# An attention stage on eight cores: scores of four head groups in one burst, one PSUM bank less for transposed probabilities

## Chip, cores and metric

One Trainium2 chip, all 8 cores, each with 4 of 32 sequences. The metric is the device time of the slowest core, in microseconds.

## What is computed

A token mixer (a long convolution kernel built from complex exponentials) makes 128 token rows of width 1024 per sequence; a class token is put ahead of them. One transformer block follows: layer norm, attention with 32 query and 8 key heads of 32, rotary positions and a causal softmax, its output product, and a feed-forward product whose weight is a sum of four scaled sign matrices.

```
q = hidden @ wq.T ; k = hidden @ wk.T ; v = hidden @ wv.T      # 32, 8, 8 heads of 32
q, k = rope(q), rope(k) ; k, v repeated 4 times
scores = q k^T / sqrt(32), causal
out = softmax(scores) v ; h = h + out @ wo.T
h = h + layernorm(h) @ W_q.T
```

The reference also selects chunks of keys, but always keeps the first 128 positions and the latest 128; with 129 positions these are all that the causal mask keeps.

## The kernel before, in words

A prelude (the first 100 us) builds the token rows and the feed-forward weight. The function transformer does the rest. Every engine walks through one hand-written list of steps, SEQ, which schedule() returns; each takes the steps that concern it, in that order, and waits on semaphores. So the place of a step in the list is its place in the queue of every engine that has a part in it.

Attention goes by units: UNIT lists 8 pairs (sequence b, key block kb), each with 16 query heads, in four quarters j of four heads. A pass u of the loop in schedule(), with j from 0 to 3, holds steps of three units:

- ("sc", u, j): TensorE multiplies queries and keys of 32 rows each (L1340). For j = 0 and 2 it does two row groups r, alternating, into banks pS[0] and pS[1], four heads m each. VectorE adds the mask into pr (L1193) and takes the row extremes (top, L1197), one quarter per step.
- ("ex", u, j): ScalarE's four exps with row sums (L1086); behind the fourth quarter the class key's exp, ecls (L1092).
- ("t", u, j): TensorE transposes the quarter's probabilities into pT[j % 2] (L1351), ScalarE copies them to pt[j] (L1098). TensorE waits until the copy of two quarters before is done, ScalarE until the values product of the unit before is done.
- ("on", u), ("rb", u), ("a", u): reciprocals of the sums on VectorE (L1203, L1205), spread by GpSimd (L1027), transposed by TensorE into pR (L1359), copied by ScalarE into ob (L1068).
- ("pv", u): TensorE's values product into pO, four column groups (L1368). ("am", u): VectorE multiplies pO by ob (L1209). ("al", u) and ("tl", u): ScalarE writes the high half (L1075), VectorE the low half (L1181) of the attention rows.
- Filling, by the table fill: ("q", n), query products with their rotation on VectorE and GpSimd (L1148, L1149, L1038, L1041); ("o", panel, b, half), output products that wait until the unit (b, half) has its tl and are added to x by VectorE (L1236); ("oc", p), the class row's (L1313, L1241); ("y", tile, half), transposes of normalised rows (L1282, L1062, L1184) with ("ms", tile) and ("m", tile) ahead of them; ("split", n) on ScalarE (L1058) and ("low", n) on VectorE (L1170) or GpSimd (L1001, n from 9 on), which split a loaded weight panel in a high and a low part; ("sums", n) on GpSimd (L1016). SyncE loads panel n when low(n - 2) and sums(n - 2) have released its buffer.

Products of items go through PSUM banks that banks_of() deals out: four (pI and pT) outside the attention range, two (pI) in it, and the two key products have pS. PSUM has eight banks: pI 2, pS 2, pT 2, pO, pR.

The table fill puts split 8 at (0,3), low 8 at (1,0), q 7 at (1,1), oc 0 and sums 8 at (1,3), split 9 and oc 1 at (2,0), low 9 at (2,1), the first o product at (2,3), and from pass 3 on one o product in every quarter. The last pass (8) has split 10 and low 10 at (8,0).

Of the kernel before, what the change touches and what calls it, by code (L numbers as in the profile page):

```python
# [8 lines left out]
F32 = mybir.dt.float32  # L9
# [3 lines left out]
ACT = mybir.ActivationFunctionType  # L13
AX = mybir.AxisListType

P = 128
# [3 lines left out]
T = 128  # L20
# [4 lines left out]
HD = 32  # L25
# [55 lines left out]
def need(engine, semaphore, value):  # L81

    if value > 0:
        engine.wait_ge(semaphore, value)
# [642 lines left out]
def schedule():  # L727
# [34 lines left out]
    for u in range(UNITS + 1):  # L762
        for j in range(4):
            if u >= 2 and j == 0:
                s += [("pv", u - 2)]
            if u >= 1:
                s += [("t", u - 1, j)]
            quarter = 4 * u + j - 1
            if 0 <= quarter < 4 * UNITS:
                s += [("ex", quarter // 4, quarter % 4)]  # L770
            if u < UNITS and j % 2 == 0:
                s += [("sc", u, j), ("sc", u, j + 1)]
            if u >= 2 and j in (1, 2):
                s += [("am", u - 2), ("al", u - 2)] if j == 1 else [("tl", u - 2)]
            if u >= 1 and j == 1:
                s += [("on", u - 1), ("rb", u - 1)]
            if u >= 1 and j == 3:
                s += [("a", u - 1)]
            s += fill.get((u, j), [])
    last = UNITS - 1  # L780
    s += [("pv", last), ("am", last), ("al", last), ("o", 1, 3, 0), ("tl", last), ("m", 2), ("o", 2, 3, 0)]
    s += [("o", 3, 3, 0), ("f", 0, 0)]
# [8 lines left out]
def banks_of(seq):  # L791

    attention = range([step[0] for step in seq].index("sc"), len(seq) - [step[0] for step in seq][::-1].index("pv"))
    bank, before, latest, turn = {}, {}, {}, 0
    for i, step in enumerate(seq):
        if step[0] in ITEMS:
            if step[0] == "k":

                bank[step], before[step] = 4 + step[1], None
                continue  # L800
            turn = (turn + 1) % (2 if i in attention else 4)
            bank[step], before[step] = turn, latest.get(turn)
            latest[turn] = step
    return bank, before
# [16 lines left out]
def transformer(nc, mem, io):  # L821
# [15 lines left out]
    with ExitStack() as ctx:  # L837
# [42 lines left out]
        pI = [ctx.enter_context(nc.psum_tensor(f"pI{i}", [P, ROWS], F32)) for i in range(2)]  # L880
        pS = [ctx.enter_context(nc.psum_tensor(f"pS{j}", [P, 4 * T], F32)) for j in range(2)]
        pT = [ctx.enter_context(nc.psum_tensor(f"pT{j}", [P, 4 * T], F32)) for j in range(2)]
        pO = ctx.enter_context(nc.psum_tensor("pO", [P, 4 * T], F32))
        pR = ctx.enter_context(nc.psum_tensor("pR", [P, 4 * T], F32))
        item_banks = pI + pT + pS

# [158 lines left out]
        def _(act):  # L1045
            for step in SEQ:
# [13 lines left out]
                elif kind in ("x", "y"):  # L1060
                    act.wait_ge(item_ready, ITEM[step] + 1)
                    nc.scalar.activation(parts_of(step)[0], source_of(step), ACT.Copy).then_inc(high_ready, 1)  # L1062
                elif kind == "a":
                    u = step[1]
# [28 lines left out]
                elif kind == "t":  # L1093
                    _, u, j = step
                    act.wait_ge(pt_ready, 4 * u + j + 1)

                    need(act, pv_done, u)
                    nc.scalar.activation(pt[j][:], pT[j % 2][:], ACT.Copy).then_inc(pt_copied, 1)  # L1098

        @block.vector  # L1100
        def _(dve):
# [54 lines left out]
            for step in SEQ:  # L1156
# [28 lines left out]
                elif kind == "sc":  # L1185
# [3 lines left out]
                    if u >= 2:  # L1189

                        dve.wait_ge(pt_ready, 4 * (u - 2) + j + 1)
                    v = quarter_of(pr[par], j)
                    V_.tensor_tensor(v, four(pS[j % 2]), mask[:].unsqueeze(1).broadcast_to([P, 4, T]),  # L1193
                                     ALU.add).then_inc(masked, 1)
# [49 lines left out]
        def _(pe):  # L1244
# [75 lines left out]
            for step in SEQ:  # L1320
# [6 lines left out]
                elif kind == "sc":  # L1327
                    _, u, j = step
                    if j % 2 == 1:
                        continue  # L1330
                    b, kb = UNIT[u]
                    if j == 0:

                        pe.wait_ge(roped, ROPES["q", 4 * kb + 3] + 1)

                    need(pe, masked, 4 * u + j)
                    for m in range(4):
                        for r in range(2):
                            rows = slice(HD * (j + r), HD * (j + r + 1))
                            last = nc.tensor.matmul(pS[r][:, m * T:(m + 1) * T], QT[rows, 4 * kb + m, tile_cols(b)],  # L1340
                                                    KT[rows, kb, tile_cols(b)], start=True, stop=True)
                            if m == 3:
                                last.then_inc(scored, 1)
                elif kind == "t":
                    _, u, j = step
                    pe.wait_ge(exped, 4 * u + j + 1)

                    need(pe, pt_copied, 4 * u + j - 1)
                    for m in range(4):
                        c = (4 * j + m) * TZ  # L1350
                        last = nc.tensor.transpose(pT[j % 2][:, m * T:(m + 1) * T], pr[u % 2][:, c:c + T], ident[:])  # L1351
                    last.then_inc(pt_ready, 1)
                elif kind == "a":
                    u = step[1]
                    pe.wait_ge(spread, u + 1)

                    need(pe, spread_copied, u)
                    for m in range(4):
                        last = nc.tensor.transpose(pR[:, m * T:(m + 1) * T], recb[:, m * T:(m + 1) * T], ident[:])  # L1359
                    last.then_inc(spread_turned, 1)  # L1360
                elif kind == "pv":
# [3 lines left out]

                    need(pe, divided, u)
                    for j in range(4):
# [76 lines left out]
```

## Time and profile before

| | |
|---|---|
| median of 3 runs | 357.05 us (356.7 to 358.35) |
| profiled execution | 357.62 us, span of its slowest core 355.8 us |
| spans of the 8 cores | 350.5 to 355.8 us |
| PE, DVE, ACT, POOL busy | 79%, 62%, 46%, 44% of the span |
| L1340 scores, PE | 256 instructions, 269 to 373 ns |
| L1086 exps, ACT | 128, 392 ns; 9.2 us idle before them |
| L1351 transposes of probabilities, PE | 128, 269 to 477 ns |
| L1098 copies of them, ACT | 32, 590 ns; 31.5 us idle before them, for the transposes |
| L1193 masks, DVE | 32, 682 ns; 16.9 us idle before them, for the scores |
| L1181 low halves, DVE | 6.6 us of PE's waits end with them |

The profile is of one execution, on its slowest core, in microseconds from the first instruction. "Idle before" is the time that an engine stood still just ahead of an instruction, and the releaser is what ended it. Matmuls overlap, so the start of the next one tells more of their pace than their own duration. The clock column is the granted share of TensorE's full clock.

### The profile page before, as it was taken

The numbers are of one execution on the slowest core, as the hardware profiler recorded it, in microseconds if no ns is written. First come the engines' busy times: TensorE is split into PE (matmuls) and PEld (weight loads), VectorE is DVE, ScalarE is ACT, GpSimd is POOL, SyncE is SP. The second block draws the span as 40 slices with busy tenths as digits, with TensorE's granted clock in tenths as the row PEclk, the third lists the DMA queues.
The fourth block names the chain that finished last, engine by engine and source line by source line (L and its number), as shares of the span: only waits on it lengthen the run. The fifth ranks groups of instructions, "written<-read, shape, count | busy, mean of one in ns | idle before, by whom it ended". The sixth has DMA issues, their size and how long they took to land.

```text
span 355.8 us, 7645 instructions; the slowest of 8 cores (350.5 to 355.8 us)
## 1 busy us (share of the span) xinstructions
PE 281.1 (79%) x3084; PEld 250.5 (70%) x3084; DVE 219.3 (62%) x365; ACT 165.0 (46%) x446; POOL 156.2 (44%) x112
## 2 busy tenths in 40 slices
PE   0244509747499999999985889988898499989996
PEld 0244509736399998888863588775877489889996
DVE  0999938896972376539689285593968653841111
ACT  1878614559415022234589286674867622230000
POOL 2468998979510029559797500010010500914000
PEclk9975656998769999999999699998999889999999
DMA  6933981795460295200333300000000120411111
GB/s 175 356 123 125 373 321 26 258 262 140 138 252 0 97 325 189 101 0 2 119 118 120 111 10 3 0 2 0 2 2 2 15 105 0 135 46 46 46 44 46
DMA packets 17203, 37.66 MB, mean 106 GB/s; under 512 B 9840, under 2 KB 12432, under 8 KB 13840
## 3 DMA queue, kind: packets, MB, share of 16 engines
q1 hardware_dynamic: 15872, 28.76, 25.2%
q0 software_dynamic: 1152, 8.39, 6.8%
q8 instruction: 25, 0.41, 0.5%
q14 instruction: 10, 0.08, 0.1%
q10 hardware_dynamic: 144, 0.02, 0.0%
HBM read 24.57 MB, written 8.40 MB: 93 GB/s over the span
## 4 chain that ended last, share of the span: by engine, by line
PE 53%; DVE 10%; issue 4%; POOL 3%; ACT 2%; DVEq 0%; POOLq 0%; ACTq 0%
PE pI L1251 26%; PE pT L1251 12%; PE pS L1340 3%; DVE pr L1193 3%; PE pS L1251 3%; PE pO L1368 3%; PE pT L1351 2%; DVE tl L1181 2%; DVE xn L1138 2%; POOL wsum L1016 2%; DVE ecls L1203 1%; PE pT L1282 1%; PE pI L1313 1%; DVE x L1236 1%; DVE ob L1209 1%
## 5 line engine op out<-in xcount | busy, mean ns | idle before, releaser
L1086 ACT ACTIVATE pr<-pr,top 128x128 f32<-128x128 f32 x128 | 49.5, 392 | 9.2 <-DVE top L1197 9.2
L669 PE MATMUL pW<-pick,base 128*128 128x32 bf16 x768 | 21.4, 184 | 28.6 <-POOL pick L361 15.2
L669 PEld LDWEIGHTS pW<-pick,base 128*128 128x128 bf16 x768 | 20.7, 101 | 29.2 <-POOL pick L361 15.2
L1251 PE MATMUL pI<-w,th 128*128 128x256 f32 x176 | 34.8, 297 | 2.9 <-DVE x L1236 2.9
L1038 POOL TENSOR_TENSOR rs<-rs,rope 128x512 f32<-128x512 f32 x10 | 20.7, 2074 | 36.7 <-DVE KT L1153 27.1
L690 PE MATMUL pW<-work 128*64 128x64 f32 x512 | 21.2, 244 | 18.4 <-DVE work L649 9.9
L1236 DVE TENSOR_TENSOR x<-pI,x 128x256 f32<-128x256 f32 x36 | 14.8, 411 | 30.5 <-PE pI L1251 30.4
L1098 ACT ACTIVATE pt<-pT 128x512 f32<-128x512 f32 x32 | 18.9, 590 | 31.6 <-PE pT L1351 31.5
L690 PEld LDWEIGHTS pW<-work 128*64 128x64 f32 x512 | 19.3, 157 | 19.8 <-issue 14.7
L1193 DVE TENSOR_TENSOR pr<-pS,mask 128x512 f32<-128x512 f32 x32 | 21.8, 682 | 16.9 <-PE pS L1340 16.9
L1251 PE MATMUL pI<-wh,th 128*128 128x256 f32 x84 | 25.5, 304 | 8.4 <-DVE tl L1181 6.6
L1251 PEld LDWEIGHTS pI<-w,th 128*128 128x128 f32 x176 | 28.1, 197 | 3.7 <-DVE x L1236 3.1
L1251 PE MATMUL pI<-w,tl 128*128 128x256 f32 x88 | 25.5, 289 | 0.0
L1027 POOL COPY last_tokens<-rec 128x512 f32<-128x512 f32 x8 | 4.9, 612 | 45.0 <-DVE rec L1205 45.0
L1086 ACT ACTIVATION_READ_ACCUMULATOR pr<-pr,top 128x1 f32 x128 | 24.5, 191 | 0.0
L1251 PE MATMUL pI<-wh,tl 128*128 128x256 f32 x84 | 24.4, 290 | 0.0
L1251 PE MATMUL pI<-wl,th 128*128 128x256 f32 x84 | 24.4, 290 | 0.0
L1251 PEld LDWEIGHTS pI<-wh,th 128*128 128x128 f32 x84 | 16.5, 197 | 10.4 <-issue 7.2
L1197 DVE TENSOR_REDUCE top<-pr 128x4 f32<-128x516 f32 x32 | 22.1, 691 | 1.1
L1058 ACT ACTIVATE wh<-stage 128x2048 fp32r<-128x2048 f32 x6 | 11.4, 1918 | 21.2 <-PE pT L1251 12.2
L1058 ACT ACTIVATE w<-stage 128x2048 fp32r<-128x2048 f32 x5 | 9.6, 1914 | 25.1 <-DMA stage<-in_panels 25.1
L1351 PEld LDWEIGHTS pT<-ident,pr 128*128 128x128 f32 x128 | 15.0, 146 | 8.7 <-issue 8.2
(236 smaller groups left out, 867.3 us busy)
## 6 DMA issues: line engine op xcount, KB each, us to landing
stage<-in_panels SPq DMA_DIRECT2D x10, 1024.0 KB, 6.2
base<-in_bases POOLq DMA_DIRECT2D x8, 1024.0 KB, 9.9
wf<-wfs SPq DMA_DIRECT2D x4, 1024.0 KB, 8.1
stage<-wf SPq DMA_DIRECT2D x4, 1024.0 KB, 4.8
x<-x_tok SPq DMA_DIRECT2D x4, 512.0 KB, 9.3
out_tokens<-x SPq DMA_DIRECT2D x16, 128.0 KB, 1.9
x_tok<-xk SPq DMA_DIRECT2D x10, 128.0 KB, 3.0
wfs<-x_tok SPq DMA_DIRECT2D x2, 512.0 KB, 5.3
```

The costliest lines, as they stand in the source:

```text
L669: last = nc.tensor.matmul(pW[n % 2 if n < LATE else 1][:, i, OB * b:OB * (b + 1)], base[n % NBASE][:, b, P * i:P * (i + 1)], pick[:, NPART ...
L690: last = nc.tensor.matmul(pK[i % 2][64 * r:64 * r + NB * NA, q * NBT:(q + 1) * NBT], G[u][:, h * NB * NA:(h + 1) * NB * NA], b[u][:, h * N ...
L1038: nc.gpsimd.tensor_tensor(both(rs[r % 2][:]), both(rs[r % 2][:]), sin, ALU.mult).then_inc(sin_done, 1)
L1058: nc.scalar.activation(wh[place_of(n)].rearrange("p i n -> p (i n)"), stage[n % 2][:], ACT.Copy).then_inc(split_high, 1)
L1086: last = nc.scalar.activation(v, v, ACT.Exp, scale=-1.0, bias=top[par][:, 4 * j + m:4 * j + m + 1], accum_out=sums[par][:, 4 * j + m:4 * j ...
L1098: nc.scalar.activation(pt[j][:], pT[j % 2][:], ACT.Copy).then_inc(pt_copied, 1)
L1193: V_.tensor_tensor(v, four(pS[j % 2]), mask[:].unsqueeze(1).broadcast_to([P, 4, T]), ALU.add).then_inc(masked, 1)
L1197: V_.tensor_reduce(tops(top[par], j), with_zero(pr[par], j), AX.X, ALU.min).then_inc(top_ready, 1)
L1236: V_.tensor_tensor(res, bank[:, 0:PW], res, ALU.add).then_inc(item_taken, 1)
L1251: last = nc.tensor.matmul(out, lhs(a, i), rhs(b, i), start=(i == blocks.start and k == 0), stop=(i == blocks.stop - 1 and k == 2))
L1340: last = nc.tensor.matmul(pS[r][:, m * T:(m + 1) * T], QT[rows, 4 * kb + m, tile_cols(b)], KT[rows, kb, tile_cols(b)], start=True, stop=True)
L1351: last = nc.tensor.transpose(pT[j % 2][:, m * T:(m + 1) * T], pr[u % 2][:, c:c + T], ident[:])
```

## The change

It alters the PSUM banks and the list of steps:

- pS has four banks, pT one, and pR is the same bank as pO. The scores of all four row groups of a unit are issued in one burst at ("sc", u, 0), into four banks; TensorE does nothing at ("sc", u, 2). It waits once, until all masks of the unit before are done.
- TensorE's t waits for ScalarE's copy of the quarter before it, as they share the bank.
- The copy of the transposed reciprocals becomes a step of its own, "ac", in quarter 0 of the pass after; pv waits for it, and a waits until am of the unit before has read the shared bank.
- In quarter 0 of a pass the order is now ac, ex of the last quarter, t, pv, sc; it was pv, t, ex, sc. In the other quarters t stays ahead of ex.
- banks_of() deals from pI and pS, with two banks from ("q", 4) on.

```diff
@@ schedule
             if u >= 2 and j == 0:
-                s += [("pv", u - 2)]
-            if u >= 1:
+                s += [("ac", u - 2)]
+            if u >= 1 and j > 0:
                 s += [("t", u - 1, j)]
             quarter = 4 * u + j - 1
             if 0 <= quarter < 4 * UNITS:
                 s += [("ex", quarter // 4, quarter % 4)]
+            if u >= 1 and j == 0:
+                s += [("t", u - 1, j)]
+            if u >= 2 and j == 0:
+                s += [("pv", u - 2)]
             if u < UNITS and j % 2 == 0:
                 s += [("sc", u, j), ("sc", u, j + 1)]
...
-    s += [("pv", last), ("am", last), ...
+    s += [("ac", last), ("pv", last), ("am", last), ...
@@ banks_of
-    attention = range([step[0] for step in seq].index("sc"), ...
+    attention = range(seq.index(("q", 4)), ...
@@ transformer
-        pS = [... for j in range(2)]
-        pT = [... for j in range(2)]
+        pS = [... for j in range(4)]
+        pT = ...
-        pR = ...
-        item_banks = pI + pT + pS
+        pR = pO
+        item_banks = pI + pS
@@ ScalarE
-                elif kind == "a":
+                elif kind == "ac":
-                    nc.scalar.activation(pt[j][:], pT[j % 2][:], ACT.Copy).then_inc(pt_copied, 1)
+                    nc.scalar.activation(pt[j][:], pT[:], ACT.Copy).then_inc(pt_copied, 1)
@@ VectorE
-                    V_.tensor_tensor(v, four(pS[j % 2]), mask...
+                    V_.tensor_tensor(v, four(pS[j]), mask...
@@ TensorE, sc
-                    if j % 2 == 1:
+                    if j > 0:
                         continue
                     b, kb = UNIT[u]
-                    if j == 0:
-                        pe.wait_ge(roped, ROPES["q", 4 * kb + 3] + 1)
-                    need(pe, masked, 4 * u + j)
+                    pe.wait_ge(roped, ROPES["q", 4 * kb + 3] + 1)
+                    need(pe, masked, 4 * u)
                     for m in range(4):
-                        for r in range(2):
-                            rows = slice(HD * (j + r), HD * (j + r + 1))
+                        for r in range(4):
+                            rows = slice(HD * r, HD * (r + 1))
@@ TensorE, t
-                    need(pe, pt_copied, 4 * u + j - 1)
+                    need(pe, pt_copied, 4 * u + j)
@@ TensorE, a
-                    need(pe, spread_copied, u)
+                    need(pe, divided, u)
@@ TensorE, pv
-                    need(pe, divided, u)
+                    pe.wait_ge(spread_copied, u + 1)
```

## Rows read from the trace of the kernel before

**Rows 1.** Windows by stage: length, busy us (instructions) of PE, PEld, DVE, ACT, POOL, clock.

```profile
203.60:216.50 12.90, 11.83 (x109) 10.11 (x108) 8.30 (x16) 9.62 (x39) 0.61 (x1) 1.00 0.10 39
```

**Rows 2.** TensorE in order of time: start us, us, line, count, idle time before.

```profile
213.37 0.36 PE L1251 MATMUL pI<-wh,th 128*128 128x256 f32 x1 [1.07 <-DVE tl L1181]
...
214.95 1.07 PE L1368 MATMUL pO<-pt,V 128*32 128x512 f32 x8
...
219.15 0.60 PE L1351 MATMUL pT<-ident,pr 128*128 128x128 f32 x4
...
221.02 0.60 PE L1351 MATMUL pT<-ident,pr 128*128 128x128 f32 x4
```

**Rows 3.** TensorE's starts within 228.15 to 228.20 and 229.73 to 229.80.

```profile
228.15 0.64 PE L1368 MATMUL pO<-pt,V 128*32 128x512 f32 x4
...
229.74 0.38 PE L1340 MATMUL pS<-KT,QT 32*128 32x128 f32 x2
```

**Rows 4.** VectorE in order of time, one steady pass.

```profile
217.73 0.69 DVE L1193 TENSOR_TENSOR pr<-pS,mask 128x512 f32<-128x512 f32 x1 [2.24 <-PE pS L1340]
...
222.74 0.69 DVE L1193 TENSOR_TENSOR pr<-pS,mask 128x512 f32<-128x512 f32 x1 [0.70 <-PE pS L1340]
...
225.40 0.74 DVE L1181 SCALAR_TENSOR_TENSOR tl<-ob,vcol,th 128x512 fp32r<-128x512 f32 x1
```

**Rows 5.** TensorE in order of time, pass 1.

```profile
172.54 1.16 PE L1340 MATMUL pS<-KT,QT 32*128 32x128 f32 x16
173.63 0.66 PE L1351 MATMUL pT<-ident,pr 128*128 128x128 f32 x4
...
179.59 0.60 PE L1351 MATMUL pT<-ident,pr 128*128 128x128 f32 x4
...
182.79 0.66 PE L1359 MATMUL pR<-ident,last_tokens 128*128 128x128 f32 x4 [0.93 <-POOL last_tokens L1027]
```

**Rows 6.** ScalarE in order of time, pass 1, and one row of pass 4.

```profile
173.57 1.92 ACT L1058 ACTIVATE w<-stage 128x2048 fp32r<-128x2048 f32 x1 [3.79 <-DMA stage<-in_panels]
175.39 0.58 ACT L1098 ACTIVATE pt<-pT 128x512 f32<-128x512 f32 x1
175.87 0.39 ACT L1086 ACTIVATE pr<-pr,top 128x128 f32<-128x128 f32 x1
...
177.51 0.58 ACT L1098 ACTIVATE pt<-pT 128x512 f32<-128x512 f32 x1
...
221.82 0.71 ACT L1075 ACTIVATE th<-ob,vcol 128x512 fp32r<-128x512 f32 x1
```

**Rows 7.** All engines in order of time, pass 2.

```profile
191.08 0.61 POOL L1027 COPY last_tokens<-rec 128x512 f32<-128x512 f32 x1 [1.83 <-DVE rec L1205]
...
191.65 4.52 POOL L1001 TENSOR_TENSOR w<-stage,w 128x2048 fp32r<-128x2048 f32 x1
...
193.53 3.19 DVE L1181 SCALAR_TENSOR_TENSOR tl<-ob,vcol,th 128x512 fp32r<-128x512 f32 x1
...
196.86 0.55 PE L1251 MATMUL pI<-wh,th 128*128 128x256 f32 x1 [4.46 <-DVE tl L1181]
```

**Rows 8.** Windows (columns as rows 1), and TensorE at 241.50 in order of time.

```profile
195.91:199.32 3.41, 2.46 (x11) 2.49 (x12) 0.81 (x1) 1.31 (x5) 3.25 (x4) 0.50 0.00 0
199.32:202.74 3.42, 3.42 (x15) 1.06 (x13) 0.84 (x2) 0.00 (x0) 1.24 (x1) 0.50 0.26 60
243.70:247.11 3.41, 3.41 (x17) 1.19 (x16) 0.42 (x1) 0.00 (x0) 0.00 (x0) 0.50 0.00 0
...
241.50 0.43 PE L1282 MATMUL pI<-ident,xn 32*128 32x32 f32 x4 [2.71 <-DVE x L1236]
```

**Rows 9.** ScalarE and VectorE in order of time, the loop's last pass.

```profile
274.57 0.60 ACT L1098 ACTIVATE pt<-pT 128x512 f32<-128x512 f32 x1 [2.09 <-PE pT L1351]
...
276.71 1.91 ACT L1058 ACTIVATE after_queries<-stage 128x2048 fp32r<-128x2048 f32 x1
...
280.33 2.91 DVE L1203 TENSOR_TENSOR ecls<-sums,ecls 128x16 f32<-128x16 f32 x1
```

More of the change, by code:

```diff
@@ L780, in schedule @@
     last = UNITS - 1
-    s += [("pv", last), ("am", last), ("al", last), ("o", 1, 3, 0), ("tl", last), ("m", 2), ("o", 2, 3, 0)]
+    s += [("ac", last), ("pv", last), ("am", last), ("al", last), ("o", 1, 3, 0), ("tl", last), ("m", 2), ("o", 2, 3, 0)]
     s += [("o", 3, 3, 0), ("f", 0, 0)]
@@ L791, in banks_of @@
 def banks_of(seq):
-    attention = range([step[0] for step in seq].index("sc"), len(seq) - [step[0] for step in seq][::-1].index("pv"))
+    attention = range(seq.index(("q", 4)), len(seq) - [step[0] for step in seq][::-1].index("pv"))
     bank, before, latest, turn = {}, {}, {}, 0
@@ L880, in transformer @@
         pI = [ctx.enter_context(nc.psum_tensor(f"pI{i}", [P, ROWS], F32)) for i in range(2)]
-        pS = [ctx.enter_context(nc.psum_tensor(f"pS{j}", [P, 4 * T], F32)) for j in range(2)]
-        pT = [ctx.enter_context(nc.psum_tensor(f"pT{j}", [P, 4 * T], F32)) for j in range(2)]
+        pS = [ctx.enter_context(nc.psum_tensor(f"pS{j}", [P, 4 * T], F32)) for j in range(4)]
+        pT = ctx.enter_context(nc.psum_tensor("pT", [P, 4 * T], F32))
         pO = ctx.enter_context(nc.psum_tensor("pO", [P, 4 * T], F32))
-        pR = ctx.enter_context(nc.psum_tensor("pR", [P, 4 * T], F32))
-        item_banks = pI + pT + pS
+        pR = pO
+        item_banks = pI + pS
         const_loaded = mem["const_loaded"]
@@ L1192, in _ @@
                     v = quarter_of(pr[par], j)
-                    V_.tensor_tensor(v, four(pS[j % 2]), mask[:].unsqueeze(1).broadcast_to([P, 4, T]),
+                    V_.tensor_tensor(v, four(pS[j]), mask[:].unsqueeze(1).broadcast_to([P, 4, T]),
                                      ALU.add).then_inc(masked, 1)
@@ L1346, in _ @@
                     pe.wait_ge(exped, 4 * u + j + 1)
-                    need(pe, pt_copied, 4 * u + j - 1)
+                    need(pe, pt_copied, 4 * u + j)
                     for m in range(4):
                         c = (4 * j + m) * TZ
-                        last = nc.tensor.transpose(pT[j % 2][:, m * T:(m + 1) * T], pr[u % 2][:, c:c + T], ident[:])
+                        last = nc.tensor.transpose(pT[:, m * T:(m + 1) * T], pr[u % 2][:, c:c + T], ident[:])
                     last.then_inc(pt_ready, 1)
```

## The prediction

> **What bounds the kernel now.** I read the windows by stage first, then TensorE's order of time in the attention loop with what ended its idle time, then VectorE's and ScalarE's for the same stretch, and the chain that ended last to see which of them hand over to each other. Only the stretch from about 158 to 292 us matters; the code ahead of it is untouched and the work behind it (o and f products, TensorE without gaps) only starts earlier or later.
>
> A steady pass of the loop takes about 13 us, of which TensorE is busy 11.83, VectorE 8.30 and ScalarE 9.62 [rows 1]. TensorE looks like the bound, but it still idles 1.07 us in each pass, and what ends that idle time is VectorE's L1181, the low half (tl) of the unit two behind [rows 2]. VectorE reaches tl only after the masks and maxima of score groups 2 and 3, and ahead of these it waits 0.70 us for the second score burst [rows 4]. So the pass is one closed ring: scores, VectorE up to tl, the first o product behind tl, transposes, values, scores. TensorE's own sum is not the ring.
>
> **The score bursts.** A burst of two row groups is 16 instructions and takes 1.16 us with its tail, 1.09 up to the next instruction [rows 5]. In its first 0.07 us two of them begin, one for each row group [rows 3], so it is eight pairs, one after the other. Whether four row groups start as a quartet no row shows. The nearest row does it with column groups: of the value products four of 512 columns begin within 0.05 us [rows 3]. Bounds for four groups in one burst: 1.1 us (quartets at the pairs' pace), 2.2 us (no gain over two bursts). I take 1.1, as the hardware here has already shown two groups of rows and four of columns at once. TensorE then does 1.1 us less per pass, 8.8 in eight passes. The Trainium skill, TensorE: Matmul & The Clock Gate, Part 3, "Measured speedup vs the span model", gives 3.07 times for four row groups where four would be ideal, so by it the burst would be an estimated 1.4 us and each pass 0.3 longer than mine; no row here tests it.
>
> What this is worth in a steady pass is read from the ring. VectorE runs from its first mask (217.73) to the wait that ends at 222.74 without another stop, 4.31 us of work, then 2.66 to tl and 0.74 for tl [rows 4]. With groups 2 and 3 already scored only the 0.70 wait goes. TensorE arrives at the o product 1.1 us earlier and waits for tl about 1.5 instead of 1.07 us. So a steady pass gains 0.70, not 1.1. It does so in passes 3, 4 and 6: -2.1. In passes 5 and 7 VectorE also does statistics and normalisations and already goes from those into the masks with no wait for scores: 0. In pass 0 the burst saved brings the q products 1.1 forward; that is counted in the next part.
>
> **One bank for the transposed probabilities, and the exp ahead of the copy.** t(u,j+1) now waits for ScalarE's copy of t(u,j). In a steady pass one o product lies between two t (219.15 and 221.02: 1.87 with t's own 0.44, so 1.43 [rows 2]), and the copies end just in time (t1 about 2.0 us after the scores, exps of quarter 0 1.54 [rows 6], the high half al 0.6 to 0.7 [rows 6], copy 0.5: t2 is copied 5.2 after the scores, TensorE wants t3 at 5.3). I cost that at nothing; without that cover it is some tenths per pass, hidden again by the wait for tl.
>
> Pass 1 has no such cover. There t(0,0), the scores and t(0,1) follow each other directly [rows 5], and q 7 stands behind t(0,1). ScalarE is held by the split of panel 8, which starts at 173.57 because its DMA lands then, and ends at 175.39 [rows 6]. The panel's load waits on GpSimd's sums and VectorE's subtraction, neither of which the change moves, so this time stays. Before, the copy of t(0,0) came right behind the split, and nobody waited for it, as t(0,1) had the other bank. After, the four exps and ecls of quarter 3 come first: 177.51 less 175.87 is 1.64 [rows 6]; then the copy, 0.58. It lands at 175.39 + 1.64 + 0.58 = 177.6. TensorE has finished the scores at 173.63 - 1.1 = 172.5 and stands for 5.1 us. t(0,1) starts at 177.65 instead of 173.63: +4.0. The 24 products of q 7 (173.63 + 0.4 to 179.59, 5.6 us [rows 5]) are late by that.
>
> The clock comes on top. After the one gap of this length in the trace (4.46 us, ended at 196.86 [rows 7]) the granted clock is 0.50 from 195.91 to 202.74, and again from 243.70 to 247.11 after a gap of 2.71 [rows 8], that is 1.2 instead of 2.4 GHz. For 3.4 to 5.9 us of low clock under running products half of that is lost, 1.7 to 2.9; with no fall, 0. The gap is as long as the first, so I take 2.1. q 7 ends at 179.59 + 6.1 = 185.7.
>
> Does it reach the end? Before, from q 7's end to the first o product (196.86) it is 17.3 us, 0.93 of it TensorE's wait for GpSimd [rows 5, 7]. After, step by step from q 7's end: t(0,2) 0.45; its copy 0.6; ScalarE exps 1.54; the copy of t(0,3), which now has to wait for its predecessor's, 0.5; exps 1.54; the reciprocals' copy ("ac", now before pv in the same bank) 0.6; pv 1.0 [rows 2]; scores 1.2; VectorE to the reciprocals of unit 1 some 3.95 of the 4.31; GpSimd's spread 0.61 and its subtraction for panel 9 4.52, and tl, which in the trace took 3.19 and ended 0.6 behind that subtraction [rows 7]: 0.6 + 0.15. Sum 17.3. The slack of 0.93 is eaten by the serial t2, copy, t3, copy. So the o product starts 6.1 late, with bounds 4.0 (no clock loss) and 6.9.
>
> **The moves of "a", "ac", ex and pv.** In steady passes pv waits for ac, which is on ScalarE where "a" was and done before the o product ends: 0. a waits for am of the unit before, done two quarters earlier: 0. t before pv: 0, both are needed. In the last pass the exps of unit 7's quarter 3 leave the path: ScalarE idles before the copy at 274.57 and then does 1.64 of exps before it starts panel 10's split at 276.71 [rows 9]. After, that split starts 1.64 earlier; GpSimd's subtraction behind it, which holds VectorE's ecls for 2.91 us [rows 9], and the o product that waits for VectorE's next step follow it: -1.6.
>
> In pass 5 TensorE loses work just ahead of its 2.71 gap (241.50 [rows 8]) and t3 comes near the gap's start, so the clock may fall a little earlier than at 243.70; 0 to 1.7, I take 1.0. Banks of q 4 to q 7 come out as before: 0.
>
> **Sum.** +6.1 - 2.1 - 1.6 + 1.0 = +3.4 on the profiled execution's 357.6: 361.0. That execution lies 0.6 above the median of the three runs, so 360.4.
>
> **Rivals.**
> (a) The clock doesn't fall in the new gap or in pass 5: +4.0 - 2.1 - 1.6 = +0.3, 357.4. For it: a gap of 1.07 per pass leaves the clock at full. Against: both gaps shown, 4.46 and 2.71, stand beside a fall [rows 7, 8].
> (b) Faster: the shifted order takes tl(0) out of GpSimd's way. If panel 9's subtraction has not begun when VectorE comes to tl, tl costs its 0.74 [rows 4] and not 3.19 [rows 7], -2.45; with no clock loss the whole is +4.0 - 2.45 - 2.1 - 1.6 = -2.2, 354.9. It decides if VectorE is at tl before the spread of unit 1 is copied. Against: the subtraction follows that copy at once, and VectorE has four operations (2.66) to do first.
> (c) Four row groups don't run at once and the burst takes 2.2 us. Then the first scores of a pass come 1.1 later on the ring, in six passes: +6.6, 367.0; half of it (the burst 1.4 to 1.6) gives 362 to 363.
> (d) The wait for tl of 1.5 us, with the work taken from TensorE beside it, lets the clock fall in one or two of passes 3, 4 and 6, each worth up to 1.7: +2 to +3, 362.5 to 363.5. For it: the gap grows towards 2.71. Against: 1.07 never did it.
> By the Trainium skill, TensorEngine Tiling (Array Packing), "PSUM Bottleneck", packing speeds up TensorE but not the emptying of PSUM, which may become the limit; that hangs together with the steady pass above, where VectorE keeps all but 0.70.
>
> **How the numbers follow.** Forecast as summed 0.47, (a) 0.17, (b) 0.10, (c) 0.10, (d) 0.16. A measurement of this kernel tells about 0.5% (1.8 us) from no change. Slower by more than that: forecast less its low tail, (c), (d), 0.70; within: (a) and that tail, 0.20; faster 0.10. The range leaves out (b) and the full (c): 357.0 to 364.0.
>
> **What would show it.** 32 score instructions in a burst within about 1.2 us, VectorE with no wait for scores inside a pass, and the first o products of passes 3, 4 and 6 closer by 0.7. TensorE's L1351 idle about 5 us for ScalarE's copy near 177, half clock in q 7, and the first o product near 203. Split of panel 10 1.6 earlier relative to the values product before it. If the wait at t(0,1) is there and the o product still starts near 197, my account of the slack is wrong; if the burst lasts over 1.5, that of the packing.

## The result, and the profile after

| | before | after |
|---|---|---|
| median of record | 357.58 us (356.7 to 358.35) | 369.9 us (362.47 to 380.26) |
| profiled execution | 357.62, slowest span 355.8 | 362.47, slowest span 360.7 |

In four of the changed kernel's five executions (364.94 to 380.26 us), all but the profiled one, 2 to 6 cores ran at a mean granted clock of 0.75 to 0.84, where the others have 0.88 to 0.92, and set the time; the ratio to the kernel before, 1.0203 (interval 1.0117 to 1.029), leaves out the two longest of these but not 367.04 and 364.94, of which the median of record holds only the first. In three later series of measurements, each on another chip, the same kernel gave 363.05 against 359.84 (1.0084), 361.91 against 357.61 (1.0136) and 361.02 against 357.69 (1.0089), no core of its 21 executions was below 0.87, and 7 of the 98 executions of the kernel before had such cores (373.44 to 383.24 us). The two questions are therefore apart: where the 3 to 5 us of the kernel's own come from, which the traces show, and why the first series read 369.9.

Two groups of instructions from the page of the changed kernel:

```profile
L1197 DVE TENSOR_TENSOR pr<-pS,mask 128x512 f32<-128x512 f32 x32 | 21.8, 680 | 15.1 <-PE pS L1342 15.1
...
L1353 PE MATMUL pT<-ident,pr 128*128 128x128 f32 x128 | 21.4, 294 | 10.8 <-ACT pt L1102 10.4
```

VectorE's idle time ahead of the masks fell only from 16.9 to 15.1 us: none is left inside a pass, and up to 3.12 us stands ahead of the first mask of each pass from pass 1 on. TensorE's idle time ahead of L1353 is new. Its waits (us in total, times, longest):

```profile
PE pT L1353 <- ACT pt L1102: 10.4, 5, 5.5
...
PE pI L1255 <- DVE tl L1185: 6.1, 3, 3.6
```

TensorE in order of time, in the columns of [rows 2], on the slowest core (core 2):

```profile
172.20 1.17 PE L1342 MATMUL pS<-KT,QT 32*128 32x128 f32 x32
178.84 1.09 PE L1353 MATMUL pT<-ident,pr 128*128 128x128 f32 x4 [5.46 <-ACT pt L1102]
...
186.86 0.60 PE L1353 MATMUL pT<-ident,pr 128*128 128x128 f32 x4
188.23 0.63 PE L1353 MATMUL pT<-ident,pr 128*128 128x128 f32 x4 [0.78 <-ACT pt L1102]
...
192.27 1.06 PE L1370 MATMUL pO<-pt,V 128*32 128x512 f32 x8 [1.39 <-ACT ob L1072]
...
199.50 0.63 PE L1353 MATMUL pT<-ident,pr 128*128 128x128 f32 x4 [2.08 <-ACT pt L1102]
...
204.34 0.55 PE L1255 MATMUL pI<-wh,th 128*128 128x256 f32 x1 [3.64 <-DVE tl L1185]
...
211.26 1.17 PE L1342 MATMUL pS<-KT,QT 32*128 32x128 f32 x32
...
220.21 0.36 PE L1255 MATMUL pI<-wh,th 128*128 128x256 f32 x1 [1.24 <-DVE tl L1185]
...
316.20 0.97 PE L1286 MATMUL pS<-ident,xn 128*128 128x128 f32 x4 [2.33 <-DVE xn L1142]
```

The burst stands at 172.20: 32 instructions in 1.17 us, 1.1 to the next start, where 16 took 1.16 before [rows 5]. Right behind it is the hole, 5.46 us at t(0,1), where t followed at once before [rows 5]. q 7 then runs from 179.6 to 186.9. The t at 188.23 and 199.50 wait 0.78 and 2.08 for a copy, the values product 1.39 for "ac" (the copy into ob), and the first o product starts at 204.34 after 3.64 us for tl [rows 7: 196.86]. ScalarE around the hole, and in the last pass:

```profile
174.65 1.91 ACT L1062 ACTIVATE w<-stage 128x2048 fp32r<-128x2048 f32 x1 [3.88 <-DMA stage<-in_panels]
176.47 0.39 ACT L1090 ACTIVATE pr<-pr,top 128x128 f32<-128x128 f32 x1
...
178.12 0.57 ACT L1102 ACTIVATE pt<-pT 128x512 f32<-128x512 f32 x1
...
275.89 0.40 ACT L1090 ACTIVATE pr<-pr,top 128x128 f32<-128x128 f32 x1
...
278.67 0.60 ACT L1102 ACTIVATE pt<-pT 128x512 f32<-128x512 f32 x1 [1.03 <-PE pO L1370]
279.17 1.91 ACT L1062 ACTIVATE after_queries<-stage 128x2048 fp32r<-128x2048 f32 x1
```

Ahead of 174.65 panel 8's DMA holds ScalarE as before [rows 6]. Then the order is split, four exps, ecls, copy, and the copy ends at 178.7, just ahead of t(0,1). In the last pass the exps (from 275.89) are done before the copy, and the split follows that at once [rows 9: 1.64 of exps lay between]. VectorE in one steady pass:

```profile
216.68 0.68 DVE L1197 TENSOR_TENSOR pr<-pS,mask 128x512 f32<-128x512 f32 x1
...
219.32 0.74 DVE L1185 SCALAR_TENSOR_TENSOR tl<-ob,vcol,th 128x512 fp32r<-128x512 f32 x1
```

The mask of group 2 (216.68) has no wait any more; before it had 0.70 [rows 4]. The windows, in the columns of [rows 1], give the clock:

```profile
176.39:179.80 3.41, 0.96 (x5) 1.00 (x6) 3.20 (x2) 2.30 (x11) 3.33 (x2) 0.50 0.00 0
179.80:183.22 3.42, 3.42 (x10) 2.65 (x10) 0.91 (x2) 2.13 (x9) 2.46 (x3) 0.50 0.12 19
211.30:223.20 11.90, 10.55 (x112) 9.09 (x108) 8.21 (x16) 9.26 (x38) 0.61 (x1) 1.00 0.08 32
312.90:316.34 3.44, 1.11 (x11) 0.93 (x10) 3.44 (x2) 0.00 (x0) 2.60 (x1) 1.00 0.61 233
316.34:319.75 3.41, 3.41 (x18) 3.41 (x18) 0.73 (x2) 0.60 (x1) 0.00 (x0) 0.50 0.11 38
```

The clock fell inside the hole and stayed at 0.50 under half of q 7. A steady pass lasts 11.98 us (score burst 211.26 to the next at 223.24) instead of 12.9, with TensorE busy 10.55 in the window of 11.90, was 11.83 in 12.90 [rows 1]. The last two windows show something new: after a wait of 2.33 us for xn (316.20 above) the clock is 0.50. In the kernel before the same wait left it at full, as its own row and window show:

```profile
312.86 0.63 PE L1282 MATMUL pT<-ident,xn 128*128 128x128 f32 x4 [2.33 <-DVE xn L1138]
...
311.60:315.00 3.40, 2.14 (x19) 2.17 (x19) 2.14 (x3) 0.60 (x1) 0.57 (x1) 1.00 0.16 54
```

From the starts of the score bursts and of unit 7's values product, the slowest core and (in brackets) the median of the eight, in us:

| stretch | before | after | change, slowest | forecast |
|---|---|---|---|---|
| start to sc(0) | 158.6 (157.3) | 159.6 (156.7) | +1.0 | 0 |
| sc(0) to sc(3), with the hole | 45.0 (44.7) | 51.7 (51.2) | +6.7 | +6.1 |
| sc(3) to sc(7) | 56.4 (56.4) | 52.9 (52.9) | -3.5 | -2.1 + 1.0 |
| sc(7) to pv(7), last pass | 29.7 (29.4) | 28.9 (28.8) | -0.8 | -1.6 |
| pv(7) to the end | 66.1 (66.1) | 67.6 (67.6) | +1.5 | 0 |
| sum of unrounded | | | +4.9 | +3.4 |

In pass 5, which lies between sc(3) and sc(7), TensorE now waits twice, first for a copy into the shared bank:

```profile
243.36 0.63 PE L1353 MATMUL pT<-ident,pr 128*128 128x128 f32 x4 [1.32 <-ACT pt L1102]
...
247.25 0.43 PE L1286 MATMUL pI<-ident,xn 32*128 32x32 f32 x4 [2.46 <-DVE x L1240]
```

### The profile page after: what moved, and what is told of

Read it like the earlier page. It is cut to its first block, busy times and chain, and to the rows that moved or that the text cites. A ratio compares the mean times of both kernels' runs of the same rounds, so it can differ in the third digit from the quotient of the medians.

```text
span 360.7 us, 7647 instructions; the slowest of 8 cores (352.5 to 360.7 us)
## 1 busy us (share of the span) xinstructions
PE 277.7 (77%) x3084; PEld 249.1 (69%) x3084; DVE 218.6 (61%) x365; ACT 164.4 (46%) x446; POOL 156.3 (43%) x112
## 4 chain that ended last, share of the span: by engine, by line
PE 50%; DVE 10%; issue 5%; ACT 3%; POOL 2%; DMA 1%; DVEq 0%; ACTq 0%; SPq 0%
PE pI L1255 25%; PE pS L1255 16%; DVE pr L1197 3%; PE pT L1353 2%; PE pO L1370 2%; DVE tl L1185 2%; PE pS L1342 2%; DVE xn L1142 2%; DMA stage<-in_panels 1%; ACT pr L1090 1%; POOL wsum L1020 1%; POOL rs L1042 1%; DVE ecls L1207 1%; DVE x L1240 1%; PE pS L1286 1%
## 5 line engine op out<-in xcount | busy, mean ns | idle before, releaser
L690 PE MATMUL pW<-work 128*64 128x64 f32 x512 | 22.2, 255 | 19.8 <-DVE work L649 10.6
L690 PEld LDWEIGHTS pW<-work 128*64 128x64 f32 x512 | 20.5, 167 | 21.1 <-issue 14.3
L1255 PE MATMUL pI<-wh,th 128*128 128x256 f32 x84 | 26.4, 314 | 8.6 <-DVE tl L1185 6.1
L1197 DVE TENSOR_TENSOR pr<-pS,mask 128x512 f32<-128x512 f32 x32 | 21.8, 680 | 15.1 <-PE pS L1342 15.1
L1353 PE MATMUL pT<-ident,pr 128*128 128x128 f32 x128 | 21.4, 294 | 10.8 <-ACT pt L1102 10.4
L1353 PEld LDWEIGHTS pT<-ident,pr 128*128 128x128 f32 x128 | 15.7, 150 | 14.2 <-issue 8.3
L1255 PEld LDWEIGHTS pI<-wh,th 128*128 128x128 f32 x84 | 17.3, 205 | 11.5 <-issue 6.9
L1255 PE MATMUL pI<-th,w 128*128 128x512 f32 x64 | 21.7, 413 | 0.0
## 6 DMA issues: line engine op xcount, KB each, us to landing
base<-in_bases POOLq DMA_DIRECT2D x8, 1024.0 KB, 10.4
```

The costliest lines, as they stand in the source:

```text
L690: last = nc.tensor.matmul(pK[i % 2][64 * r:64 * r + NB * NA, q * NBT:(q + 1) * NBT], G[u][:, h * NB * NA:(h + 1) * NB * NA], b[u][:, h * N ...
L1197: V_.tensor_tensor(v, four(pS[j]), mask[:].unsqueeze(1).broadcast_to([P, 4, T]), ALU.add).then_inc(masked, 1)
L1255: last = nc.tensor.matmul(out, lhs(a, i), rhs(b, i), start=(i == blocks.start and k == 0), stop=(i == blocks.stop - 1 and k == 2))
L1353: last = nc.tensor.transpose(pT[:, m * T:(m + 1) * T], pr[u % 2][:, c:c + T], ident[:])
```

## The experiments

The runs come from four series of measurements, each on one chip, with the kernel before beside the others; ratios are to that one. The time is that of the slowest core. Where the text speaks of the median core, it means the middle of the eight cores' spans in an execution, and of that the median over all executions of a run; for a stretch, it means the middle of the eight cores in the profile.

**The changed kernel and the kernel before, again.** No edit. The theories: the first series' 369.9 belongs to that chip and that hour, or to the kernel.

> The changed kernel unchanged, to see how its executions spread. Theory A (a wait in pass 1, and a lower clock that the four-wide score bursts call forth on some cores): most executions have cores at a mean clock of 0.82 to 0.84 where the undisturbed ones have 0.89, and those cores end 6 to 10 us later; median 364 to 370 us. Rival B (the spread belongs to the chip and the moment): the kernel before shows such cores as often in the same call, and the changed kernel's median is 360 to 363 us, the profiled execution's +4.9 over the one of before.

> The kernel before, unchanged, with the clock of each core listed. Theory A: all cores 0.90 to 0.91, spans 350 to 356 us in nearly all executions. Rival B: cores at 0.82 to 0.84 in as many executions as the changed kernel shows in this call.

Measured: changed kernel 363.05, ratio 1.0084 [1.0052, 1.0116]; kernel before 360.39, 1.0009 [0.999, 1.0028]. The two later repeats:

> The changed kernel unchanged once more, on whichever chip this call gets, since its first measurement (369.9 us median, ratio 1.020) and the second (363.05, 1.0084) differ. If the cores at 0.82 of the clock in the first belong to that chip and moment, none or few appear here and the ratio is again 1.007 to 1.012. If the changed kernel calls them forth, they appear here and not in the kernel before: ratio above 1.015.

> The changed kernel unchanged, a fourth time. So far 1.020 (several executions with cores at 0.82 of the clock), 1.008 and 1.014 (none). If such cores come with the changed kernel, some of these executions show them and the kernel before in the same call does not; if they come with a chip, all kernels of the call or none. Without them I expect 1.008 to 1.014, as the sum of +3.4 us says (1.0095).

They gave 1.0136 [1.0107, 1.0166] and 1.0089 [1.0065, 1.0113]. The kernel costs 0.8 to 1.4%, that is 3.2 to 4.3 us; on the median core it is 2.0 to 2.3 us. Why the first series read 369.9 is not explained by any run.

**Two bursts of two row groups in the changed kernel.**

```diff
-                    if j > 0:
+                    if j % 2 == 1:
                         continue
...
-                        for r in range(4):
+                        for r in range(j, j + 2):
```

> The changed kernel with its scores again in two bursts of two row groups (quarters 0 and 2 of a pass), all else as changed; nothing is left out. In the profile: VectorE waits 0.70 us for the second burst again in passes 3, 4 and 6, the stay at the first copied quarter in pass 1 remains 5.4 us, and passes 3 to 6 take together 2.8 to 3.5 us more than changed. Theory A on the clock: no core falls to 0.82 to 0.84, so the median is about 362.5 + 3 = 365 us and the executions lie within 1%. Rival B: it spreads as the changed kernel does, median 368 or more. Rival C (the burst's gain isn't its own but the new order's): passes as short as changed, 12.0 us.

Measured: 366.67, 1.0185 [1.0146, 1.0224], 3.6 us more than the changed kernel on the same chip. VectorE in order of time has the wait of 0.7 back in every steady pass, and the pass of sc(3) takes 12.8 us where it was 12.0:

```profile
217.32 0.69 DVE L1197 TENSOR_TENSOR pr<-pS,mask 128x512 f32<-128x512 f32 x1 [0.72 <-PE pS L1343]
```

So the single burst is worth about 1% here (2.0 us on the median core), and the loss comes from the rest of the change. Of the 0.94 us that a steady pass gained, 0.8 is the burst's.

**One bank for the transposes, in the kernel before.** All t go to pT[0], and TensorE's t waits for the copy of the quarter before; nothing else.

```diff
-                    need(pe, pt_copied, 4 * u + j - 1)
+                    need(pe, pt_copied, 4 * u + j)
```

> The kernel before with one part of the change alone: the transposed probabilities always in the same bank, so TensorE's transposes wait for ScalarE's copy of the quarter before. Bursts, order and the reciprocals' own bank stay as before; nothing is left out. If this bank is the loss: in pass 1 TensorE stands 2 to 3 us at the second transposed quarter (the copy of the first comes right behind ScalarE's split here, without the exps' 1.64), product 7 starts that much later, the passes 3 to 6 stay within 0.2 us of before, and the whole is 2 to 5 us slower than before (1.006 to 1.014). If the order of exps and copy is the loss instead, it is within 1 us of before.

Measured: 361.45 against 358.19, 1.0094 [1.0062, 1.0125]. sc(0) to sc(3) is 47.7 where it was 45.0, and the steady passes take 12.9 and 13.2 us as before: where an o product lies between two t the shared bank costs nothing. TensorE in order of time shows the holes in pass 1 and 2 and the first o product at 199.44:

```profile
176.14 0.63 PE L1351 MATMUL pT<-ident,pr 128*128 128x128 f32 x4 [2.44 <-ACT pt L1098]
...
191.92 1.09 PE L1351 MATMUL pT<-ident,pr 128*128 128x128 f32 x4 [2.05 <-ACT pt L1098]
...
199.44 0.55 PE L1251 MATMUL pI<-wh,th 128*128 128x256 f32 x1 [2.53 <-DVE tl L1181]
```

**Old order in pass 1 alone, in the changed kernel.** t(0,0) goes back ahead of the exps there.

```diff
-            if u >= 1 and j > 0:
+            if u >= 1 and (j > 0 or u == 1):
...
-            if u >= 1 and j == 0:
+            if u >= 2 and j == 0:
```

> The changed kernel with the old order in quarter 0 of pass 1 alone (copy of the transposed quarter ahead of the exps); nothing is left out. By my sum the exps are 1.64 us of the 5.4 us stay: it falls to 3.8, product 7 starts 1.6 earlier and the time is 361 to 362 where the changed kernel has 363 in this state of the chip (ratio to before 1.002 to 1.006). Rival (the exps only change places with what ScalarE does next, their time comes back behind the first copy): the stay falls but the pass-2 scores and the time stay, ratio 1.007 to 1.010.

Measured: 359.76, 1.0049 [1.0018, 1.008], within the ratio expected. The changed kernel had 1.0084 to 1.0136 in its three repeats, so between two fifths and two thirds of the loss is gone; it wasn't measured beside this one. ScalarE's split and TensorE at t(0,1):

```profile
174.62 1.91 ACT L1062 ACTIVATE w<-stage 128x2048 fp32r<-128x2048 f32 x1 [4.66 <-DMA stage<-in_panels]
...
177.16 1.09 PE L1353 MATMUL pT<-ident,pr 128*128 128x128 f32 x4 [4.60 <-ACT pt L1102]
```

From the start of the split to t(0,1) it is 2.54 us, and 4.19 in the changed kernel (174.65 to 178.84): the exps' 1.65. The hole itself is shorter by 0.86 only, as TensorE came to it 0.8 earlier on this core. sc(0) to sc(3) is 49.7, 2.0 less than 51.7.

**q 7 into the hole.** Item q 7 moves from (1,1) to (1,0), so that it lies between t(0,0) and t(0,1).

```diff
-(1, 0): [("low", 8)], (1, 1): [("q", 7)],
+(1, 0): [("low", 8), ("q", 7)],
```

> The changed kernel with the query product 7 ahead of the second transposed quarter of pass 1 (in quarter 0 instead of 1), so that it covers ScalarE's split, exps and copy; nothing is left out. If the 5.4 us stay at the one bank of transposed probabilities is the loss: it goes to under 0.6 us, no half clock in product 7, the first output product starts 5 to 6 us earlier than changed, and the execution takes 356 to 358 us, 0.990 to 1.000 of before. Rival (what comes behind, the serial copies and the later reciprocals, holds the output product up anyway): the first output product moves by under 2 us and the time stays above 360.

Measured: 360.21, 1.0005 [0.9982, 1.0028]: better than the changed kernel by 2.8 us, but short of the 356 to 358 expected. TensorE in order of time tells why:

```profile
182.31 0.63 PE L1353 MATMUL pT<-ident,pr 128*128 128x128 f32 x4 [0.78 <-ACT pt L1102]
184.32 0.63 PE L1353 MATMUL pT<-ident,pr 128*128 128x128 f32 x4 [1.38 <-ACT pt L1102]
186.97 1.11 PE L1361 MATMUL pO<-ident,last_tokens 128*128 128x128 f32 x4 [2.02 <-POOL last_tokens L1031]
```

The hole before q 7 is closed, but TensorE waits 0.78 and 1.38 us for the serial copies, and 2.02 us for GpSimd: the latter's part in q 7's rotation now stands ahead of the spread of the reciprocals. The queue that the item was moved past was GpSimd's, and I had not counted it.

**q 7 behind the reciprocals.** On top of that move, ("on", 0) and ("rb", 0) go ahead of q 7, so that GpSimd spreads first.

```diff
-(1, 0): [("low", 8), ("q", 7)],
+(1, 0): [("low", 8), ("on", 0), ("rb", 0), ("q", 7)],
...
-            if u >= 1 and j == 1:
+            if u >= 2 and j == 1:
```

> The changed kernel with query product 7 ahead of the second transposed quarter of pass 1, and, unlike q7_first, the reciprocals of unit 0 and their spread on GpSimd ahead of product 7's rotation; nothing is left out. If what was left of the loss in q7_first was GpSimd's queue (2.02 us in which TensorE waited for the spread, with 2.6 us of rotation ahead of it): that wait goes under 0.5 us, the scores of pass 2 come 1 to 2 us earlier than in q7_first, and the time is 0.992 to 0.998 of before. Rival (the serial copies of one bank hold the pass up, 0.78 and 1.38 us of waits): the scores of pass 2 move by under 0.5 us and the ratio stays at 1.000.

> q7_behind_rb in more rounds, beside the changed kernel: does the change beat the kernel before once pass 1 is covered? By its profile the passes 0 to 2 take 0.4 us more or less than before and passes 3 to 6 take 3.5 less: ratio 0.988 to 0.994. If its first figure (0.990) was the luck of where the clock falls, 0.995 to 1.000.

Measured: 354.98, 0.9899 [0.9859, 0.9939], and in five rounds on another chip 354.43, 0.9917 [0.9885, 0.9949], beside the changed kernel's 361.02. This beats both kernels. What the kernel before would gain by the same two moves was not measured. sc(0) to sc(3) is 45.5 us on the median core and 47.8 on the slowest (51.2 and 51.7 in the changed kernel), and steady passes stay at 12.0. TensorE on the slowest core, second run:

```profile
176.93 0.63 PE L1353 MATMUL pT<-ident,pr 128*128 128x128 f32 x4 [0.67 <-ACT pt L1102]
178.33 0.63 PE L1353 MATMUL pT<-ident,pr 128*128 128x128 f32 x4 [0.78 <-ACT pt L1102]
180.35 1.09 PE L1353 MATMUL pT<-ident,pr 128*128 128x128 f32 x4 [1.39 <-ACT pt L1102]
...
193.00 0.80 PE L1353 MATMUL pT<-ident,pr 128*128 128x128 f32 x4 [2.09 <-ACT pt L1102]
...
197.84 0.55 PE L1255 MATMUL pI<-wh,th 128*128 128x256 f32 x1 [3.19 <-DVE tl L1185]
```

TensorE's waits for a copy sum to 7.0 us in six, the longest 2.1, where they were 10.4 in five with one of 5.5. What is left ahead of the first o product is tl at 3.20 us beside GpSimd, as before.

**The same with two bursts.** q 7 behind the reciprocals, with the edit of two_bursts.

> q7_behind_rb (product 7 covers the wait of pass 1) with its scores in two bursts of two row groups again; nothing is left out. It prices the four-wide burst where the hole in pass 1 is closed. By the ring it loses 0.7 to 0.95 us in passes 3, 4 and 6 and about 1 in passes 0 to 2 together: 3 to 4 us slower than q7_behind_rb, ratio to before 0.998 to 1.001. Rival (the gain of q7_behind_rb is the order of exps and copy alone, the bursts are worth nothing): ratio 0.988 to 0.992, as q7_behind_rb.

Measured: 359.04, 1.0029 [1.0, 1.0057]. Against 0.9899 and 0.9917, measured in two other series, the single burst is worth 1.1 to 1.3% here too, and 1.7 to 2.2 us on the median core. The first pair (363.05 to 366.67, beside each other) gave about the same size.

**Panel 9 earlier, on top of q 7 behind the reciprocals.** Split 9 goes ahead of t(1,0), low 9 ahead of sums 8, to take GpSimd's subtraction from beside tl.

```diff
-        (1, 3): [("oc", 0), ("sums", 8)], (2, 0): [("split", 9), ("oc", 1)], (2, 1): [("low", 9)],
+        (1, 3): [("oc", 0), ("low", 9), ("sums", 8)], (2, 0): [("oc", 1)],
...
+            if (u, j) == (2, 0):
+                s += [("split", 9)]
```

> q7_behind_rb with the split of panel 9 ahead of the first transposed copy of pass 2 and GpSimd's subtraction of it ahead of the sums of panel 8, so that tl of unit 0 need not sit it out; nothing is left out. If tl's 3.2 us is that wait: tl falls to 0.75, the first output product starts about 2 us earlier than in q7_behind_rb, ratio 0.983 to 0.988. Rival (VectorE's reciprocals now meet the subtraction instead and wait as long): ratio 0.988 to 0.994.

> early_split9 again, beside q7_behind_rb in one call. If the earlier subtraction is a gain by itself it is 0.5 to 1.5 us faster than q7_behind_rb here; if it only moves the wait from tl to the reciprocals, it is equal or up to 2 us slower.

Measured: 356.33, 0.9962 [0.9936, 0.9987], and 356.89, 0.9968 [0.9949, 0.9988]: worse than without it. VectorE and TensorE of the second run:

```profile
188.92 2.18 DVE L1209 TENSOR_TENSOR ecls<-sums,ecls 128x16 f32<-128x16 f32 x1
...
193.89 1.64 DVE L1187 SCALAR_TENSOR_TENSOR tl<-ob,vcol,th 128x512 fp32r<-128x512 f32 x1
...
196.05 1.12 PE L1363 MATMUL pO<-ident,last_tokens 128*128 128x128 f32 x4 [4.33 <-POOL last_tokens L1033]
```

tl fell from 3.20 to 1.64, but ecls now took 2.18 (0.17 with GpSimd idle), and the spread of the reciprocals stood behind sums 8 on GpSimd, which held TensorE for 4.33. The stretch sc(0) to sc(3) is 46.0 us on the median core, where it was 45.5. So rival (b)'s mechanism is there, a VectorE operation grows while GpSimd works on a panel, but moving the panel only moves the meeting.

**The exps ahead of t in quarter 0, in the kernel before.** Only that, with both banks for the transposes.

```diff
-            if u >= 1:
+            if u >= 1 and j > 0:
                 s += [("t", u - 1, j)]
...
+            if u >= 1 and j == 0:
+                s += [("t", u - 1, j)]
```

> The kernel before with another part alone: in quarter 0 of a pass the exps of the unit's last quarter come ahead of its first transposed copy (values product, exps, transposes, scores); two banks, two bursts; nothing is left out. My reading: in the last pass ScalarE's split starts 1.6 us earlier and the output product behind GpSimd's subtraction too; pass 1 loses nothing, as the second transposed quarter has its own bank; whole -1.6 us, 0.993 to 0.998 of before. Rival: the order costs by itself (the copy of quarter 0 comes 1.6 us later in each pass and someone waits for it): slower than before by 1 us or more.

> ex_first (kernel before, only exps ahead of the copy in quarter 0) again, in more rounds and beside the variants of the changed kernel. First measured 0.989, where my sum had 1.6 us, 0.9955. If the rest is a fall of the clock in the last pass that some cores escape, cores with that fall end 2 us after those without, and the ratio is again 0.988 to 0.993; if it was scatter, 0.994 to 0.997.

Measured: 354.65, 0.9893 [0.984, 0.9946], then on another chip 357.51, 0.9996 [0.9969, 1.0022]. Neither interval holds the other's value. The profile of the second run tells the two apart, here the span of its slowest core and the same window of two cores:

```profile
core 6: 356.2 us, clock 0.899
...
280.90:287.70 6.80, 5.64 (x26) 5.64 (x27) 4.40 (x10) 1.19 (x2) 1.54 (x3) 0.50 0.43 154
...
280.90:287.70 6.80, 4.23 (x36) 3.96 (x40) 6.00 (x11) 1.90 (x4) 2.75 (x3) 1.00 0.44 157
```

The first window is core 6's, the second core 4's. Seven cores have the clock at full from 280.9 to 287.7; core 4 takes 26.2 us for sc(7) to pv(7) and 66.1 for the rest. Core 6, at 0.50 in that window, takes 28.7 and 67.6, and it alone sets the time of this execution: 356.2, where the next core has 353.5 and the middle of the eight 349.9. Over all executions the median core gains 3.5 us in the first measurement (351.1 against 354.6) and 2.6 in the second (350.9 against 353.5), while the slowest core gained 3.5 and 0.1.

## Why the prediction was wrong

The forecast was 360.4, 1.0094 of the kernel before; the median of record is 369.9, outside 357.0 to 364.0. The direction was right, and the three later series gave 1.0084, 1.0136 and 1.0089. By the prediction's own steps:

- **The failed step: from the profiled execution to the median, and the range.** I put the sum against the profiled execution (357.6 + 3.4) and took 0.6 off to reach the median, as if all executions had one distribution of clocks. The profiled execution of record, 362.47, is 1.5 above the sum and within the range. The median lies 7.4 above that execution, because it holds executions whose slowest cores ran at a mean clock of 0.75 to 0.84, and no term or rival had that. What lowered their clock stays open: the repeats didn't bring it back, and their 361.02 to 363.05 lie within the range.
- **The near agreement of the repeats is in part luck.** In the profiles of record the terms miss by +1.0 (start of the loop), +0.6 (the hole), -2.4 (passes 3 to 7 up to the last scores) and +2.3 (last pass and what follows). The two large misses cancel.
- **The burst: right.** 1.1 us for four row groups, as taken; the bound of 2.2, rival (c), is out. By the Trainium skill, TensorE: Matmul & The Clock Gate, Part 3, "Measured speedup vs the span model", which has 3.07 times for four row groups, the burst would take an estimated 1.4 us. The trace has 32 instructions in 1.17 us, where 16 took 1.16 before, so the measurement decides: the third and fourth group cost nothing here.
- **The steady pass: right in the mechanism, too small.** The wait of 0.70 went, and the ring closed through tl as said. It gained 0.94, of which two_bursts gives 0.8 back. Most of what is above 0.70 I put down to the move of pv behind t. In the chain of waits (start, us, what) of the kernel before, t comes behind the column-tiled values product and costs 0.59:

```profile
228.22 1.00 PE pO L1368 x8
229.22 0.59 PE pT L1351 x4
```

and after it comes behind the o product and costs 0.44. The kernel before shows the same 0.44 for a t between an o product and scores (first line):

```profile
221.18 0.44 PE pT L1351 x4
...
221.88 0.44 PE pT L1353 x4
222.32 1.00 PE pO L1370 x8
223.31 1.10 PE pS L1342 x32
```

In both kernels this t lies on the ring, so the difference is 0.15 per pass, which I had costed at nothing. No run tests that move alone. TensorE waits 1.24 for tl, not the 1.5 forecast; with it rival (d) fell, no steady pass lost its clock. Three passes at 0.94 make -2.8, not -2.1.
- **Pass 5: the fall came earlier, its price was wrong.** Before, the clock fell 2.2 us after the wait for x had ended (243.7, after 241.50); now it fell 0.8 us after (248.1, after 247.25). Both falls lasted 3.4 us, and the pass took 16.7 instead of 17.3, so -0.6 where I had +1.0. With the -2.8 of the steady passes that is -3.5 in all, unrounded. The +1.0 did show elsewhere in part: of the 32 cores in the four profiles of the changed kernel seven took 17.8 or 17.9 us. On one of them (again_after, core 0) the fall began inside the wait and lasted 6.8 us.
- **The hole: right.** 5.46 us at t(0,1) (5.1), clock at 0.50 under q 7, so rival (a) is out; q 7's end to the first o product 17.5 (17.3 in the account); first o product at 204.34 (forecast about 203, start 1.0 later). +6.7 against +6.1. The account of the serial copies (waits of 0.78, 2.08 and 1.39 for ac) was needed for it.
- **The exps' share of the hole: right**, 1.64 forecast, 1.65 in t_first_pass1.
- **Rival (b):** VectorE's tl still took 3.21 beside GpSimd's subtraction. The order didn't take it out of the way.
- **The last pass and what follows: wrong in size, and the reason is the clock.** The split did move 1.64 earlier relative to its copy. But sc(7) to the end took 96.5 us on the slowest core, 95.8 before. The cores no longer go alike. In the profile of record six cores took 28.8 or 28.9 us and then 67.6 or 67.7; core 2 among them has a fall in the last pass and another behind the wait for xn. Core 1 took 26.1 and 66.1. A window of the last pass on core 2 (the clock at 0.50), and about the same stretch of work on core 1:

```profile
285.60:289.00 3.40, 2.65 (x12) 2.65 (x13) 1.92 (x5) 0.00 (x0) 0.70 (x2) 0.50 0.57 205
...
282.20:285.60 3.40, 3.13 (x27) 3.13 (x28) 2.82 (x6) 0.95 (x2) 0.61 (x1) 1.00 0.77 275
```

Before, all eight cores took one course: 29.3 to 29.7, then 66.1 to 66.7. The change opens a course that is 3 us shorter and one that is 1 us longer; the metric takes the slowest core, and in each of the four profiles of the changed kernel that was a core on the longer one. So my -1.6 became +0.7 where it is measured. I had read the tail as work that "only starts earlier or later".
- **Start of the loop:** 1.0 later on the slowest core, while the median core was 0.6 earlier: I take that for scatter of the prelude, which the edits leave alone.

## What to carry to other kernels

A bank that is freed by sharing puts the other engine's copy on the path wherever no work lies between two producers; look for the pass where the filling is missing, and move an item there, counting every queue that the item is moved past. Where the slowest of eight cores is the metric, the clock can fall on some of the cores behind an edit and not on others, and the gain of the others doesn't show: read the stretch on all cores, not on one. A sum against a single profiled execution has no term for executions of another kind, so a range that is made of the sum's bounds alone is too narrow.

## What the hardware did that I had not expected

- 32 score instructions of four row groups took 1.17 us, 16 of two took 1.16.
- Four full-array transposes took 0.59 us behind the column-tiled values product and 0.44 behind full-array products, with the scores behind them both times.
- The same wait of 2.33 us (for xn, behind the loop) left TensorE's clock at full in the profile of before and at 0.50 in that of after. In the four profiles of the changed kernel the cores took three courses, by the time of pass 5, of sc(7) to pv(7), and of the rest: 13 took 16.7, 28.8 or 28.9, and 67.6 or 67.7 us; 12 took 16.7, 26.1, and 66.1 to 66.7; seven took 17.8 or 17.9, 27.6 or 27.7, and 66.1 to 66.8. Why a fall in one place goes with one in another is not shown.
- ecls, a VectorE operation of 0.17 us, took 2.18 when it fell beside GpSimd's work on a panel in pass 2, as the 2.91 of the last pass had shown [rows 9]; tl took 0.74 alone, and 1.64 or 3.20 beside such work.
